# A vision tower on one core: the first out-projection block, the square sums and the gating of half B in another order

## The edit

On VectorE the gating of half B comes ahead of half A's variance, and the adding of half B's squares ahead of both mixes of half A. On TensorE the first out-projection block comes ahead of half A's square sums. No instruction is added or dropped.

```diff
             add_squares(0)
+            gate(1)
             gated_variance(0)
-            gate(1)
+            add_squares(1)
             dve.wait_ge(rstd_ready, 5)
             mixed(0)
-            add_squares(1)
             mixed(1)
             moments(0, TILES + 1)
...
             ssd(3)
             pe.wait_ge(wout_scaled, DC)
+            out_projection(0)
             y_sums(0)
-            out_projection(0)
             out_projection(1)
             y_sums(1)
```

## What the kernel has to compute

```python
y = Y + x * D_param[:, None]
y = y.reshape(b, L, D_INNER)                    # D_INNER = 384
y = y * silu(z)                                 # the gate
y = y * rsqrt(mean(y * y, axis=-1, keepdims=True) + 1e-05) * norm_w
h = h + y @ W_out.T                             # the out-projection, D = 192
h = h + _L0_ffn_ref(_layernorm(h, axis=-1), ...)
```

## Baseline

| | |
|---|---|
| time, median of 3 runs | 130.02 us (129.99 to 130.15) |
| the profiled execution's own time | 130.69 us |
| its span | 128.6 us |
| PE busy | 116.2 us (90%) |
| VectorE (DVE) busy | 67.0 us (52%) |
| ScalarE (ACT) busy | 50.9 us (40%) |
| GpSimd (POOL) busy | 39.8 us (31%) |

### One profiled run, no edit

The page is one execution under the profiler, slowest core; times in us unless marked ns, Lnnn a source line. Parts: engine busy times, 40 slices in busy tenths (PEclk is TensorE's granted clock), DMA queues, the critical chain, the costliest instruction groups (busy, mean ns, idle before and its releaser), DMA issues.

```text
span 128.6 us, 2478 instructions
## 1 busy us (share of the span) xinstructions
PE 116.2 (90%) x902; PEld 93.1 (72%) x902; DVE 67.0 (52%) x230; ACT 50.9 (40%) x133; POOL 39.8 (31%) x66
## 2 busy tenths in 40 slices
PE   5938999999998999988988999999999999999930
PEld 2314456887976776877775657999999999999930
DVE  1099991460998995587661767638233033111130
ACT  4144432721543999733023583003713522541300
POOL 7200000220296180002420006772556653433050
PEclk9999999999999999999999999999999999999998
DMA  3999999999999999998003000488463311100010
GB/s 60 355 404 397 324 315 267 247 283 293 304 326 311 283 281 304 312 314 217 3 5 122 0 0 26 103 91 147 139 90 51 59 25 31 47 7 0 4 34 20
DMA packets 13287, 21.23 MB, mean 165 GB/s; under 512 B 1752, under 2 KB 9290, under 8 KB 13274
## 3 DMA queue, kind: packets, MB, share of 16 engines
q1 hardware_dynamic: 11978, 18.95, 49.7%
q0 software_dynamic: 1152, 1.93, 9.3%
q10 hardware_dynamic: 144, 0.17, 0.9%
HBM read 19.51 MB, written 1.97 MB: 167 GB/s over the span
## 4 chain that ended last, share of the span: by engine, by line
PE 59%; DVE 20%; ACT 8%; DMA 5%; issue 2%; POOL 1%; SPq 1%; POOLq 0%; DVEq 0%
PE ps L1412 12%; PE ps L1399 8%; DVE arena L761 8%; PE ps L1382 6%; PE ps L1149 6%; PE ps L1403 5%; DMA arena<-wtok_dram 5%; PE ps L1363 4%; DVE arena L837 4%; PE ps L1103 3%; PE ps L1371 2%; PE ps L1311 2%; PE ps L1358 1%; DVE arena L899 1%; DVE arena L874 1%
## 5 line engine op out<-in xcount | busy, mean ns | idle before, releaser
L694 ACT ACTIVATE arena<-ps,b 128x128 f32<-128x128 f32 x48 | 13.2, 375 | 28.0 <-PE ps L1403 28.0
L451 POOL TENSOR_TENSOR rstd<-var,minus_half 128x2 f32<-128x2 f32 x8 | 5.5, 697 | 45.4 <-DVE var L783 24.5
L1412 PE MATMUL ps<-w,arena 128*128 128x192 f32 x96 | 17.0, 328 | 0.0
L1072 DVE SCALAR_TENSOR_TENSOR arena<-ps,arena 128x192 f32<-128x192 f32 x8 | 3.3, 418 | 25.3 <-PE ps L1412 21.0
L1149 PE MATMUL ps<-arena 128*128 128x193 f32 (+1 forms) x64 | 13.5, 343 | 2.8 <-DVE arena L761 2.8
L1412 PEld LDWEIGHTS ps<-w,arena 128*128 128x128 f32 x96 | 15.4, 190 | 0.2
L1149 PEld LDWEIGHTS ps<-arena 128*128 128x128 f32 (+1 forms) x64 | 10.2, 189 | 7.3 <-DVE arena L761 5.7
L761 DVE SCALAR_TENSOR_TENSOR arena<-arena,vec 128x192 f32<-128x192 f32 (+1 forms) x31 | 12.5, 418 | 1.6 <-ACT arena L564 0.7
L511 POOL DMA_INDIRECT out<-arena,tok_w x8 | 8.0, 1005 | 16.0 <-DVE arena L1072 15.2
L1399 PE MATMUL ps<-xr,w1a 128*128 128x128 f32 x96 | 12.0, 275 | 0.0
L496 POOL DMA_INDIRECT arena<-expert_rows,tok_u x8 | 7.9, 981 | 13.2 <-DVE tok_u L999 11.1
(11 more groups left out here) (183 smaller groups left out, 183.9 us busy)
## 6 DMA issues: line engine op xcount, KB each, us to landing
w<-w_dram SPq DMA_DIRECT2D x9, 576.0 KB, 12.6
w1a<-w1a_dram SPq DMA_DIRECT2D x9, 384.0 KB, 11.6
arena<-wtok_dram SPq DMA_DIRECT2D x7, 480.0 KB, 7.4
w1b<-w1b_dram SPq DMA_DIRECT2D x18, 96.0 KB, 11.9
arena<-xT_dram SPq DMA_DIRECT2D x6, 256.0 KB, 8.9
win<-win_dram SPq DMA_DIRECT2D x1, 676.5 KB, 11.2
token_base<-h SPq DMA_DIRECT2D x4, 96.5 KB, 3.5
expert_rows<-u SPq DMA_DIRECT2D x1, 384.0 KB, 2.6
```

The costliest lines, as they stand in the source:

```text
L694: last = act.activation(hT[:, j % 2, f * P:(f + 1) * P], ps[:, l1_bank(j, f), l1_cols(f)], ACT.Gelu, bias=bias[:, f:f + 1])
L1412: last = mm(ps[:, 4 + j % 2, 0:D], hT[:, j % 2, f * P:(f + 1) * P], w2[:, expert(j), f], start=(f == 0), stop=(f == FC - 1))
```

## On the chip

New time over old: 0.9975, so close to no change.

The kernel with the change took 129.83 us (median of 21 runs, 129.47 to 130.14) against 130.15 us for the kernel before in the same rounds (21 runs, 129.70 to 130.44). The ratio is 0.9975 with a 95% interval of 0.9966 to 0.9985: faster by 0.33 us, the interval being 0.20 to 0.44.

The account below looks back on a forecast made before the run. TensorE was taken as busy over the whole span, with TensorE, VectorE and GpSimd handing over where the change acts. The chain starting about 0.4 earlier was to survive: 130.02 - 0.40 = 129.62 us, range 129.45 to 129.88.

Parts of the forecast that it names:

- The projection block fills TensorE's gap and the sums come 0.45 later: TensorE after the state blocks: a projection block fills the gap from about 57.3; half A's sums run 58.3 to 58.9.
- VectorE gates half B early and adds its squares until 60.0: VectorE: gates half B 57.75 to 58.85, takes the variance about 58.95, adds half B's squares (0.88) until 60.0 while GpSimd works.
- From the end of the sums to the end of the power takes 0.99, as before: Half A's sums to GpSimd's power: 59.44 - 58.45 = 0.99 carried over, so the scale comes at 59.9 instead of 59.44.
- The second mix 0.4 earlier than 60.80, and the transposes with it: VectorE mixes tiles 0 and 1 at about 60.0 and 60.4, the second formerly 60.80; the transposes wait for that chain.
- Half B's projection, released 0.85 earlier, no longer stands in front of the transposes: TensorE: half B's projection, released 0.85 earlier, no longer stands in front of the transposes, at 63.46 before.
- All of it reaches the end: After the transposes: what follows hangs on them, so the 0.4 survives to the end, 130.02 - 0.40 = 129.62.
- The other side: TensorE's block starts no earlier than 57.87: sums end 59.5, power 60.5, second mix 61.0, kernel 130.2; no separate chance given.

## Review

### Why the prediction was right, and where a term was off

The main cause of the measured gain is VectorE's order. Before, VectorE waited 0.76 us for the square sums of half A (tiles 0 and 1 of four), and then ran the gating of half B (1.09) and the adding of its squares (0.88) on the way to the second mix, the second of two operations that scale half A's projected rows and add them to `h`. Rows of the kernel before that show the wait, the adding and half B's projection (those between them left out):

```profile
58.48 0.16 DVE L908 TENSOR_SCALAR var<-ps 128x2 f32<-128x2 f32 x1 [0.76 <-PE ps L1304]
60.00 0.88 DVE L899 TENSOR_TENSOR arena<-arena 128x256 f32<-128x256 f32 x2
61.40 2.20 PE L1311 MATMUL ps<-wout,arena 128*128 128x192 f32 x12
```

The change puts the gating where VectorE waited for the sums and the adding where it would wait for GpSimd's power, which makes the scale of half A's rows. VectorE's order alone, with TensorE as before, shortened the stretch from half B's state blocks to the transposes by 0.24 us, of 0.36 with the whole change, and brought the time to 0.9988 (0.9979 to 0.9996) of the kernel before; the whole change brought it to 0.9975.

Point by point, with the changed kernel's times put 0.29 later so that both begin the stretch alike (it began at 56.09 in its profile, and at 56.38 before):

- *The projection block fills TensorE's gap and the sums come 0.45 later.* Forecast 57.3 for the block and 58.3 to 58.9 for the sums; measured 57.24 and 58.32 to 58.82. Right. What it is worth was not split up in advance, and the runs show it: this swap on TensorE alone made the stretch 0.38 longer, because VectorE then waited 1.14 for the sums; beside VectorE's new order it brought 0.12, because the second mix no longer waited 0.39 for the second block.
- *VectorE gates half B early and adds its squares until 60.0.* Measured 57.64 for the start of the gating and 59.95 for the end of the adding. Right, and with TensorE's swap in place both halves are needed: with the adding put back between the mixes, VectorE idled 0.89 ahead of the first mix, the stretch grew to 7.32 from 7.08 before the change, and the kernel was slower than before, 1.0011 (1.0002 to 1.0020). The two halves were not run apart with TensorE's old order.
- *From the end of the sums to the end of the power takes 0.99, as before.* This is the term that was mis-sized. It took 59.77 - 58.53 = 1.24, since GpSimd's power itself took 0.96 instead of 0.72. The forecast carried the old duration over, though the work beside it had changed from gating (one operand from PSUM) to adding (both from SBUF). With a small operation put in so that the power started ahead of the adding, it took 0.72 again. On the path this cost 0.23 by an estimate from these rows: the adding began at 58.77, and where it waits for no scale, the first mix follows the adding's start by 0.80 (58.51 to 59.31 with VectorE's order alone), which would be 59.57; it came at 59.80, VectorE having idled 0.15 for GpSimd.
- *The second mix 0.4 earlier than 60.80, and the transposes with it.* The two mixes take 0.74 and one takes about 0.41, so the second began at 59.80 + 0.74 - 0.41 = 60.13, which is 60.42 in the old time: 0.38 earlier. The transposes came 0.36 earlier. The number is right, in part by luck: without the longer power the second mix would by the same estimate have begun at 60.19, 0.61 earlier. The forecast set the first mix at 60.0, though by the estimate above it could have come at 59.57 + 0.29 = 59.86, and the second 0.40 behind it instead of 0.33; these 0.21 nearly cancelled the 0.23 of the power.
- *Half B's projection, released 0.85 earlier, no longer stands in front of the transposes.* It began 0.94 earlier, at 60.17 + 0.29 = 60.46 against 61.40. Before, the transposes followed it without a gap on TensorE; now TensorE idled 0.44 between them. Right.
- *All of it reaches the end.* 0.36 at the transposes, 0.33 by the ratio (0.20 to 0.44), 0.40 forecast. The forecast of 129.62 rests on a median of 130.02; in the rounds of the comparison the kernel before took 130.15, and 0.13 of the distance to the measured 129.83 is that.
- *The other side, a block that starts no earlier than the sums did, for 130.2.* It started 0.63 before that, at 57.24 against 57.87.

The Trainium skill bears on the mis-sized term. Its page "SBUF — State Buffer", section "Who interferes with whom", says that a VectorE instruction with two SBUF inputs contends with a GpSimd instruction that reads SBUF, and that one with at most one SBUF input, outside the two-port modes, does not. The traces agree where the VectorE operation starts first: with a lead of 0.04 to 0.05 for VectorE, the power took 0.72 beside the gating and 0.96 beside the adding. Where the power started first, it took 0.72 beside the adding too.

### What to carry to other kernels

When an engine waits twice in a row on a chain through other engines, look for two pieces of ready work and put one into each wait; filling only the first moves the idle time to the second: here 0.76 of waiting for the sums became 0.89 of waiting for the power. Filling another engine's gap ahead of the product that this engine waits for cost 0.38 here by itself and paid, with 0.12, once the waiting engine had something to do. When work is moved beside an operation of a neighbouring engine, don't carry that operation's old duration over: ask what both read, and which starts first.

### What the runs showed of the hardware

A GpSimd power of two elements a lane took 0.72 us beside VectorE's gating and beside an idle VectorE, and 0.96 where a VectorE addition of two SBUF operands had started 0.04 ahead of it, in both profiles of the changed kernel. Where the power started first, by 0.07 or 0.16, it took 0.72, and the two additions beside it took 0.88, no longer than with GpSimd idle. The Trainium skill's page "SBUF — State Buffer", section "SBUF: two separate sides", says that whichever starts first holds the shared ports for its whole instruction and the other fully blocks. The 0.96 fits this in part: the power grew by 0.24, while the first of the two additions, 0.43 long, had 0.39 left when the power began. The other way round it is not seen: by it the addition that began 0.07 behind the power would have been held back, and it took no more than 0.43 again. Here the measurement decides; what the power holds, and for how much of its 0.72, no run shows.

With TensorE's swap alone, five of eleven executions took 131.59 to 132.15 us at a mean granted clock of 0.972 to 0.976, and with half B's adding put back between the mixes two of twelve took 132.34 and 132.07 at 0.972 and 0.984. These are the two kernels in which TensorE idles longest ahead of half B's sums, 1.41 and 1.26 us; in the kernel before (0.43 there) and in all others no execution fell below 0.985. No such execution was profiled, so where in the span the clock fell, and whether that idle time is the cause, stays open.
